# Centring one attention's output weights in a later stage, and loading a function table ahead of a copy

**Profiler page.** How to read it: one execution, slowest core, us unless ns; L and a number is a source line. 1 busy time by engine, 2 the same in 40 slices (tenths; PEclk the granted TensorE clock), 3 DMA queues, 4 the chain that set the end, 5 groups by cost and what they waited for, 6 DMA issues and landing times.

```text
span 116.3 us, 2756 instructions; the slowest of 8 cores (114.7 to 116.3 us)
## 1 busy us (share of the span) xinstructions
PE 107.6 (93%) x1018; PEld 93.8 (81%) x1018; DVE 67.7 (58%) x234; ACT 69.2 (59%) x201; POOL 32.8 (28%) x65
## 2 busy tenths in 40 slices
PE   6989999899998999999799998999989798999991
PEld 6968888799996778887589994679667586999991
DVE  1339358624474788836655985796774874641151
ACT  4021841576366699989627528896561645794740
POOL 6118954548300300020099304115043003000000
PEclk9999999999999999999999999999999999999999
DMA  2887999999999999970000000000000000000000
GB/s 44 101 250 145 281 215 314 282 319 298 332 306 333 354 320 314 334 303 23 0 3 6 0 3 0 0 6 0 0 3 6 0 0 0 0 0 0 6 0 23
DMA packets 4047, 14.30 MB, mean 123 GB/s; under 512 B 577, under 2 KB 1730, under 8 KB 3394
## 3 DMA queue, kind: packets, MB, share of 16 engines
q1 hardware_dynamic: 4034, 14.13, 40.7%
HBM read 14.06 MB, written 0.07 MB: 121 GB/s over the span
## 4 chain that ended last, share of the span: by engine, by line
PE 65%; DVE 12%; ACT 12%; DMA 5%; issue 3%; SPq 1%; POOL 0%; DVEq 0%
PE bank L1669 14%; PE bank L1688 10%; PE bank L1398 5%; PE bank L1576 5%; ACT hs L597 5%; DMA params<-params_in 5%; PE bank L1368 2%; PE bank L1562 2%; DVE negmb L948 2%; PE bank L1392 1%; ACT early L681 1%; ACT L772 1%; PE bank L1650 1%; PE bank L1640 1%; PE bank L1805 1%
## 5 line engine op out<-in xcount | busy, mean ns | idle before, releaser
L1669 PE MATMUL bank<-xnT,moe 128*128 128x128 f32 x144 | 19.5, 277 | 0.0
L1669 PEld LDWEIGHTS bank<-xnT,moe 128*128 128x128 f32 x144 | 17.6, 192 | 0.0
L724 ACT ACTIVATE hs<-bank,moe 128x128 f32<-128x128 f32 x44 | 12.8, 364 | 6.6 <-PE bank L1669 6.6
L1688 PE MATMUL bank<-moe,hs 128*128 128x128 f32 x120 | 16.6, 278 | 0.0
L1688 PEld LDWEIGHTS bank<-moe,hs 128*128 128x128 f32 x120 | 14.8, 192 | 0.4
L1562 PE MATMUL bank<-ones 128*128 128x128 f32 x70 | 13.0, 328 | 1.1 <-POOL ones L424 1.1
L1562 PEld LDWEIGHTS bank<-ones 128*128 128x128 f32 x70 | 11.6, 241 | 1.0 <-POOL ones L424 1.0
L1097 DVE SCALAR_TENSOR_TENSOR acc<-bank,wgt,acc 128x128 f32<-128x128 f32 x16 | 5.6, 348 | 10.4 <-PE bank L1688 10.1
L417 POOL TENSOR_TENSOR rstd<-mv,neghalf 128x1 f32<-128x1 f32 x6 | 3.5, 578 | 27.4 <-DVE mv L837 27.4
L550 ACT ACTIVATE early<-bank 128x384 f32<-128x384 f32 (+2 forms) x12 | 5.9, 499 | 6.0 <-PE bank L1789 2.4
L1576 PE MATMUL bank<-early 128*128 128x128 f32 x48 | 6.6, 281 | 0.0
(11 more groups left out here) (380 smaller groups left out, 240.3 us busy)
## 6 DMA issues: line engine op xcount, KB each, us to landing
moe<-moe_in SPq DMA_DIRECT2D x4, 1028.0 KB, 19.7
moe<-moe_in SPq DMA_DIRECT2D x4, 768.0 KB, 11.3
moe<-moe_in SPq DMA_DIRECT2D x4, 514.0 KB, 12.7
params<-params_in SPq DMA_DIRECT2D x1, 1100.0 KB, 18.0
params<-params_in SPq DMA_DIRECT2D x1, 802.0 KB, 8.8
params<-params_in SPq DMA_DIRECT2D x1, 768.0 KB, 15.1
params<-params_in SPq DMA_DIRECT2D x1, 455.0 KB, 5.8
early<-gens_in SPq DMA_DIRECT2D x1, 384.0 KB, 5.6
```

What stands on the lines that cost most here:

```text
L724: last = nc.scalar.activation(hs[:, e % RING, 128 * c:128 * (c + 1)], src[:, 128 * c:128 * (c + 1)], ACT.Gelu, bias=expert(m, e)[:, bias_a ...
L1669: last = mm(dst, expert(m, e)[:, cols], xnT[:, n], start=True, stop=True)
L1688: last = mm(down_at(m, e), left, right, start=c == 0, stop=c == CHUNKS[m] - 1)
```

**Old kernel.**

- time, median of 3: 117.52 us (117.46 to 117.72)
- the profiled execution's own time: 118.1 us
- its span on the slowest core: 116.3 us (all cores 114.7 to 116.3)
- TensorE busy (PE): 107.6 us, 93%
- VectorE busy (DVE): 67.7 us, 58%
- ScalarE busy (ACT): 69.2 us, 59%
- GpSimd busy (POOL): 32.8 us, 28%
- share of the chain that ended last: PE, DVE, ACT: 65%, 12%, 12%
- granted TensorE clock, eight cores: 0.999 to 1.0 of full speed

**Computes.**

```python
x = x + L0_xattn(layernorm(x), ctx)   # 16 heads of 8
x = x + L0_ffn(layernorm(x))          # mixture of 8 experts, rotated and gated
x = x + L1_xattn(layernorm(x), ctx)
x = x + L1_ffn(layernorm(x))          # second mixture, SiLU gates
x = x + L2_xattn(layernorm(x), ctx)   # causal; ends in out @ Wo.T
x = x + L2_ffn(layernorm(x))          # quantised
x = x + L3_xattn(layernorm(x), ctx)   # linear attention, softmax of q
x = x + L3_ffn(layernorm(x))

def _layernorm(x):
    m = mean(x); v = var(x)
    return (x - m) / sqrt(v + eps)

# L2_ffn
def _act_quant(x):
    scale = 127.0 / clip(max(abs(x), axis=-1), 1e-05)
    return clip(round(x * scale), -128, 127) / scale
gate = silu(_bitlinear(x, w_gate)); up = _bitlinear(x, w_up)
return _bitlinear(gate * up, w_down)
```

**Modification.** The centring of the third attention's output weights moves, on ScalarE, from the end of the first mixture (m = 0) to behind expert 5 of the second (m = 1). In the quantised stage the load of the exponential's table moves ahead of the wait for the long product and its copy.

```diff
@@ experts(m), ScalarE
                         act.wait_ge(params_loaded[4], 16)
                         nc.scalar.activation(weights_scaled[e - 2], par(("l2_wg", "l2_wu", "l2_wd")[e - 2]), ACT.Abs,
                                              accum_out=wabs[:, e - 2:e - 1]).then_inc(wabs_ready, 1)
+                    if m == 1 and e == 5:
+                        last_output_weights()
                 if m == 1:
...
                 if m == 0:
                     output_weights()
-                    last_output_weights()
                     act.wait_ge(yT_ps, 1)
                     copy(yT[:], bank[4][:, xnT_at]).then_inc(yT_ready, 1)
@@ bit_ffn(), ScalarE
                 for c in HALVES:
                     nc.scalar.activation(hgate[:, c], bank[0][:, c], ACT.Silu, scale=asc[:, 4:5]).then_inc(gate_ready, 1)
+                act.preload_act_table(ACT.Exp)
                 act.wait_ge(final_weights, 1)
                 copy(wq_final, bank[3][:]).then_inc(final_weights, 1)
-                act.preload_act_table(ACT.Exp)
                 act.wait_ge(scale_ready, 1)
```

**Forecast.** At both places the chain of waits was taken to run through ScalarE, with TensorE bounding the second mixture. Gains of 0.65 + 0.25 = 0.90 us, 0.87 kept, gave 116.65 us, range 116.35 to 117.05.

**Effect.** Change in run time: -0.79%.

| | before | after |
|---|---|---|
| time, median | 117.65 us (117.46 to 117.91, 10 runs) | 116.72 us (116.51 to 117.14, 9 runs) |
| ratio, 95% interval | | 0.9921 (0.9908 to 0.9934) |
| span of the profiled execution, slowest core | 116.3 us | 114.9 us |
| spans of the cores | 114.7 to 116.3 us | 113.7 to 114.9 us |
| TensorE busy | 107.6 us, 93% | 106.5 us, 93% |

The kernel became faster by 0.79%, that is 117.65 x 0.0079 = 0.93 us (0.78 to 1.08). ScalarE does the same work as before; it only does it in another order. The two spans differ by 1.4 us, more than the times do, since the profiled execution of the kernel before was itself a long one: 118.1 us, beside 116.7 us for the one after.

The account below looks back on a forecast made before the run.

Parts of the forecast that it names:

- the prediction's sum: End of the first mixture 0.65 us plus quantised stage 0.25 us, 0.90 us together, of which 0.87 us was kept.
- the correction: End of the first mixture: 0.65 us counted rather than 0.73, as line 1737's matmul cannot move before those ahead of it.
- Almost all of it is kept: After the first mixture: work behind the matmul moves along, the next attention is a serial chain, so the 0.65 us mostly stays.
- with 0.15 us to spare: Second mixture, behind expert 5's gate: ScalarE idles 0.96 us, the moved work needs 0.73 to 0.8 us, so it fits.
- the strongest way to be slower: Second mixture: centring overruns its gap, delays expert 6's gate, TensorE waits in each following expert; 117.8 us, slower chance 0.03.

**Why the prediction was right.**

The measured gain has two causes that add up. The main one: ScalarE no longer centres weights ahead of the copy of the first mixture's transposed sum (`yT`), for which TensorE's next matmul waited. With that part of the change alone the kernel took 117.03 us beside 117.77 us, 0.74 us less. The smaller one: in the quantised stage the load of the exponential's table now runs before the copy of the long product (the fourth attention's query weights), where it fills the time that ScalarE had waited for that product (0.23 us). With that part alone it took 117.48 us beside 117.77 us, 0.28 us less. Both together gave 0.93 us; the prediction's sum was 0.90 us, of which it kept 0.87 us. Its 116.65 us was reckoned from three runs of the kernel before (117.52 us). With ten runs that kernel stands at 117.65 us, and the change at 116.72 us. The steps of the prediction, one by one:

- *Without the centring the copy can start 0.73 us earlier, and 0.65 us arrive at the first mixture's output gate, since the matmul between them cannot move before those ahead of it.* The copy came 0.72 us earlier after its transpose (0.47 us instead of 1.19 us), and VectorE's gate value 0.70 us (1.32 us after the transpose instead of 2.02 us). The direction of the correction was right and its size too large, 0.08 us where 0.02 us were lost: the matmul starts before the four ahead of it are shown to end.
- *Almost all of it is kept.* All of it was. With that part of the change alone, the lead over the kernel before was 0.70 us at the gate value, 0.70 us at the second mixture and 0.70 us at the last sum. In two traces of the whole change the slowest core had 0.66 and 0.71 us at the second mixture. So what follows the matmul (residual, normalisation, the TensorE work queued behind it) moved with it, and nothing took the lead away again. It is the order that counts: with the centring kept in the first mixture but put just behind the copy, the kernel took 116.64 us beside 117.77 us, a gain as large as the change's within the noise.
- *The moved work fits into ScalarE's idle time behind expert 5 of the second mixture, with 0.15 us to spare.* It fitted, and 0.23 us of waiting for TensorE were left. But the room was larger than this reading gave: with the centring done twice there, over 1.5 us of work in a gap of 0.96 us, the ratio to the kernel before was 0.9917, beside 0.9918 for the change. The gap before ScalarE's next instruction is only the first of the reserves. Where VectorE had to wait for the late gate (0.20 or 0.21 us, on three of eight cores), it gave that up from the 0.81 us that it otherwise waited for TensorE ahead of the next expert. The loss to 117.8 us that the prediction named as the strongest way to be slower did not come even with twice the moved work.
- *With the table load first, ScalarE's rounding of the second half starts 0.25 to 0.35 us earlier, and 0.25 us pass on, limited by VectorE's conversion of the first half.* It started 0.34 us earlier: 0.23 us of idle time filled by the load, and 0.11 us because copy and rounding overlap once no load stands between them. VectorE's two conversions then ran back to back, in 0.76 us instead of 1.03 us, and 0.27 us passed on.
- *The reader of the long product's copy comes over 2 us later.* In the trace of the change the copy ended at 84.06 us and the matmuls with those weights started at 86.67 us, so the later copy held nothing up.

In the price of the switch a rule and the trace differ. The Trainium skill, in "ScalarE: Activation LUTs", section "What ACT_TABLE_LOAD costs", states about 1283 ns for the load and about 1380 ns more for a drain at every switch to another set. The load took 1.28 us in every trace here, and the trace agrees on that. The drain is not seen: before the change, the copy ended at 84.12 us and the rounding started at 85.43 us, 1.31 us with the load, so the measurement decides for 1.31 us. The same section lets back-to-back instructions of ScalarE overlap by about 93 ns; here copy and rounding overlapped by 0.11 us, which agrees to within 0.02 us.

**What to carry to other kernels.**

On an engine that works in program order, look for independent work standing directly ahead of the instruction that the chain waits for, and put it behind; one place further back was enough here, and where it went mattered little as long as the engine idled there. A function-table load belongs into a wait that exists anyway, right after the last user of the old table: here that filled a wait of 0.23 us, and the two instructions that the load had parted overlapped again, for 0.11 us more. Before calling a gap too small for moved work, follow its result to the next engine: what that engine already waits for is room as well.

**What the runs showed that was not expected.**

The doubled centring, with some 0.8 us of extra work, cost nothing that could be measured (ratio 0.9917 beside 0.9918), though it overran its gap of 0.96 us and made VectorE wait 0.20 or 0.21 us on three of eight cores. And the matmul on the copied `yT`, which had waited 0.44 us, gained 0.70 us at its end once it no longer waited. Of the other 0.26 us, 0.10 us is its own length (0.49 us after the pause, 0.39 us when it follows others), and 0.16 us is the stretch in which it now overlaps the end of those ahead of it.
